# Loading the heads of the next attention group in one run instead of one head per unit

**Profiler page.** How to read it: one execution, slowest core, us unless ns; L and a number is a source line. 1 busy time by engine, 2 the same in 40 slices (tenths; PEclk the granted TensorE clock), 3 DMA queues, 4 the chain that set the end, 5 groups by cost and what they waited for, 6 DMA issues and landing times.

```text
span 1697.2 us, 24567 instructions
## 1 busy us (share of the span) xinstructions
PE 1570.4 (93%) x9238; PEld 1168.7 (69%) x9238; DVE 1135.0 (67%) x1758; ACT 906.3 (53%) x1672; POOL 341.7 (20%) x326
## 2 busy tenths in 40 slices
PE   6999999999899896799999899899999999999986
PEld 5565555666566663667799687698777788876654
DVE  7877755888688875824472873883775873546777
ACT  5233236887688774545552475552576633553453
POOL 1424533554433330020001110012100002000100
PEclk9999999999999997799999999999999999999998
DMA  9657567888888856456667666477676566665642
GB/s 358 222 199 297 182 171 229 257 244 238 244 217 220 204 150 242 162 175 223 218 198 222 230 229 231 143 243 220 230 238 225 197 214 199 234 195 181 224 180 99
DMA packets 129370, 364.29 MB, mean 215 GB/s; under 512 B 15954, under 2 KB 45266, under 8 KB 113892
## 3 DMA queue, kind: packets, MB, share of 16 engines
q1 hardware_dynamic: 128964, 362.59, 66.4%
q10 hardware_dynamic: 288, 0.13, 0.0%
HBM read 276.55 MB, written 86.11 MB: 214 GB/s over the span
## 4 chain that ended last, share of the span: by engine, by line
PE 71%; DVE 12%; ACT 7%; DMA 5%; issue 3%; SPq 2%; POOL 1%; DVEq 0%; ACTq 0%
PE ps L1609 20%; PE ps L1621 7%; PE ps L548 6%; PE ps L1041 4%; PE ps L1634 4%; PE ps L1028 4%; PE ps L1064 3%; PE ps L1524 3%; PE ps L1552 3%; PE ps L1579 3%; PE ps L1567 3%; PE ps L1509 3%; ACT a_p L1143 2%; DMA a_k<-qk_split 2%; SPq L259 2%
## 5 line engine op out<-in xcount | busy, mean ns | idle before, releaser
L1609 PE MATMUL ps<-m_y_split,m_win 128*128 128x512 f32 x1536 | 389.2, 407 | 8.3 <-issue 7.8
L1609 PEld LDWEIGHTS ps<-m_y_split,m_win 128*128 128x128 f32 x1536 | 287.8, 191 | 78.8 <-issue 14.0
L1085 DVE TENSOR_REDUCE a_negmax<-ps 128x1 f32<-128x640 f32 (+7 forms) x176 | 180.8, 1027 | 74.1 <-PE ps L1031 73.0
L1143 ACT ACTIVATE a_p<-ps,a_negmax 128x128 f32<-128x128 f32 (+7 forms) x256 | 188.7, 749 | 32.2 <-DVE a_negmax L1085 29.8
L1621 PE MATMUL ps<-m_wods,m_y_split 128*128 128x316 f32 x768 | 177.5, 319 | 0.9 <-DVE m_hT L1806 0.9
L1041 PE MATMUL ps<-ident,a_p 128*128 128x128 f32 x1152 | 161.3, 280 | 1.4 <-DVE a_pT L1098 1.2
L1028 PE MATMUL ps<-a_k,a_q 128*128 128x512 f32 (+3 forms) x384 | 127.1, 408 | 28.3 <-ACT a_p L1143 15.3
L1844 ACT ACTIVATE m_turned<-ps 128x512 f32<-128x512 f32 x128 | 74.7, 595 | 132.3 <-PE ps L1509 122.6
L1041 PEld LDWEIGHTS ps<-ident,a_p 128*128 128x128 f32 x1152 | 126.8, 144 | 3.7 <-DVE a_pT L1098 2.2
L1621 PEld LDWEIGHTS ps<-m_wods,m_y_split 128*128 128x128 f32 x768 | 126.1, 189 | 3.8 <-issue 2.4
L1193 POOL TENSOR_SCALAR a_w_two<-a_w_raw 128x512 fp32r<-128x512 f32 (+1 forms) x64 | 80.4, 1256 | 195.0 <-DMA a_w_raw<-in_mlp_inT 105.4
(11 more groups left out here) (217 smaller groups left out, 2948.4 us busy)
## 6 DMA issues: line engine op xcount, KB each, us to landing
m_win<-mlp_in_split SPq DMA_DIRECT2D x128, 512.0 KB, 4.2
m_wods<-mlp_out_split SPq DMA_DIRECT2D x96, 316.0 KB, 3.3
m_wod<-in_wod1T SPq DMA_DIRECT2D x64, 316.0 KB, 2.9
p_xT<-in_xT SPq DMA_DIRECT2D x16, 1024.0 KB, 9.4
p_x<-in_x SPq DMA_DIRECT2D x16, 1024.0 KB, 10.5
a_q<-qk_split SPq DMA_DIRECT2D x64, 256.0 KB, 6.9
a_k<-qk_split SPq DMA_DIRECT2D x128, 128.0 KB, 6.9
mlp_in_split<-a_w_two SPq DMA_DIRECT2D x32, 512.0 KB, 3.5
```

Of the source, the lines that this page charges most:

```text
L1085: V.tensor_reduce(negmax[:, n % 4, 0:len(units[n][3])], by_head(n, score_banks(n)), AX_X, ALU.max, negate=True).then_inc(max_ready, 1)
L1143: m = S.activation(dst[:, j, :], src[:, j, :], ACT.Exp, bias=negmax[:, n % 4, j:j + 1], accum_out=rsum[:, si % 2, q * 4 + hh:q * 4 + hh + 1])
L1609: m = nc.tensor.matmul(bank_of("m", blk, step), win[s][:, wl, ic, :], y[k], start=(ic == 0 and p3 == 0), stop=(ic == HCH - 1 and p3 == 2))
```

**Timings so far.**

- time, median of 3: 1698.98 us (1698.97 to 1700.97)
- profiled execution: 1698.97 us, span 1697.2 us
- PE busy: 1570.4 us, 93%
- DVE busy: 1135.0 us, 67%
- ACT busy: 906.3 us, 53%
- POOL busy: 341.7 us, 20%
- DMA read and written: 276.55 MB and 86.11 MB, 214 GB/s over the span
- attention on TensorE: about 270 to 635 us
- chain that ended last: PE 71%, DVE 12%, ACT 7%, DMA 5%, SyncE's queue 2%

**Task.**

```python
q = rope(q, pos); k = rope(k, pos)
scores = jnp.einsum('bqhd,bkhd->bhqk', q, k) / np.sqrt(HD).astype(np.float32)
scores = jnp.where(mask, scores, jnp.float32(-1e+30))      # causal
p = jax.nn.softmax(scores, axis=-1)
o = jnp.einsum('bhqk,bkhd->bqhd', p, v)
...
gate = jnp.einsum('bli,oi->blo', g_in, mlp_in_w[0])        # weights split beside the attention
up = jnp.einsum('bli,oi->blo', u_in, mlp_in_w[1])
```

**Patch.** Before, SyncE issued the loads of the next group's four heads at units 2, 3, 4 and 5 of the first set, one head at each, and the values after the fourth. Now all four heads and the values are issued at unit 3. A head is two transfers of 256 KB and four of 128 KB. The stores of the output and the weight pieces keep their units. Where a piece falls on unit 2, the old order put it behind the first head, and the new one puts it ahead of all four; where one falls on unit 3 or 4, it now follows all four. By `pieces_at`, a piece falls on unit 2 in groups 0, 2, 4 and 6, on unit 3 in group 1 and on unit 4 in groups 3 and 5.

```diff
             load_raw(0)
             for n, (si, u) in enumerate(beside):
-                if n < NU and si % 3 == 0 and u in (2, 3, 4, 5) and sets[si][0] + 1 < fours:
+                if n < NU and si % 3 == 0 and u == 3 and sets[si][0] + 1 < fours:
                     f4 = sets[si][0] + 1
-                    load_head(4 * f4 + u - 2)
-                    if u == 5:
-                        load_v(f4)
+                    for h in range(4):
+                        load_head(4 * f4 + h)
+                    load_v(f4)
                 if si and u == n_units[si] - 1:
                     store_o(si - 1)
                 for u in pieces_at(n):
                     if u:
                         store_two(u - 1)
                     load_raw(u + 1)
```

**Predicted.** The prediction took the last heads' landing, behind SyncE's fixed order, as bounding the attention: 3.2 + 2 + 2 - 3 = 4.2 us later, about 3.5 us reaching the end. So 1699 + 3.5 = 1702.5 us, range 1694 to 1709 us.

**Outcome.** The edit cost 0.61% of the run time.

| | before | after |
|---|---|---|
| time, median | 1701.57 us (1698.97 to 1703.86, 6 runs) | 1712.40 us (1707.98 to 1715.47, 6 runs) |
| ratio | 1 | 1.0061, 95% interval 1.0043 to 1.0080 |
| profiled execution | 1698.97 us, span 1697.2 us | 1711.99 us, span 1710.2 us |
| last output of the attention (VectorE, `a_oT`) starts at | 635.29 us | 648.02 us |

The change made the kernel slower by 0.61%, 10.4 us. (The ratio and its interval are estimated from the single runs, and "slower by" is the ratio times the time before. It is not quite the difference of the medians, 10.8 us here; the same holds for the experiments.) Between the two profiled executions the last output of the attention is 12.7 us later and the span 13.0 us longer: nearly all of it is there before the MLP starts, and within 0.3 us nothing came or went behind it.

What follows compares the result with a forecast made beforehand.

Steps and rivals of the forecast that it cites:

- the direction: Whole kernel: slower was held likeliest, chance 0.47, against 0.33 for no change and 0.20 for faster.
- What sets the end: Attention: the landing of the last group of heads, keys at 583.3 us, sets its end; all that follows moves with it.
- A piece ahead of the first head costs: SyncE's queue, even groups: waiting for GpSimd's piece before issuing heads loses 3.2 us at group 0, 2 us at 2 and 4.
- One microsecond back for each odd group: SyncE's queue, groups 1, 3 and 5: the piece goes behind heads it used to precede, giving 1 us back for each.
- nothing at group 6: SyncE's queue at group 6: the weight piece now ahead of the first head was to cost nothing.
- A part of the lateness is absorbed: End of the kernel: about 3.5 of 4.2 us reach it, since the queue has small slack left between the groups.
- The way to the faster side: Attention: groups 4 and 6 landing earlier removes TensorE waits, GpSimd's waits absorb lost issue time; about 1693 us, faster chance 0.20.

**Why the direction was right and the size was not.**

**Main cause.** The change took the weight piece out from among the four heads of each group. SyncE issues heads and weight pieces in one order, and a piece can be stored only when GpSimd has split it, which in turn needs the raw piece landed. While heads are issued, a piece's step (store, raw load, split) runs beside them and costs little more than its issue: the runs of heads became only 1.5 us shorter without it. With none among the heads, one more step per group has to be waited for between the groups: until the last group's values were issued, SyncE's waits for GpSimd rose from 93.4 us in 30 to 106.9 us in 36, the last group's values were issued 11.8 us later, and the attention ended 12.7 us later. The kernel lost 10.4 us (ratio 1.0061). With the heads still in one run, but one piece issued inside it, the ratio was 1.0014 (0.9995 to 1.0033); with two pieces inside it, 0.9942. So neither the dense run of transfers nor its place at unit 3 is to blame; the loss comes and goes with the pieces inside. That each piece costs the same isn't shown: with the change in groups 0, 2, 4 and 6 alone the ratio was 1.0067 (1.0044 to 1.0091), in groups 1, 3 and 5 alone 1.0013 (0.9997 to 1.0029), and with all heads at unit 2, which takes the piece out too but puts none ahead of the heads, 1.0035 (1.0014 to 1.0056). Why the even groups weigh so much more stays open in part.

**What sets the end: right.** The prediction took the landing of the last group's keys as the end of the attention. It moved by 13.2 us and the attention's end by 12.7 us, and in six kernels in which TensorE waited for these keys the last output came 59.1 to 61.4 us after the issue of the last values, wherever that stood between 574 and 587 us.

**A piece ahead of the first head costs: right at group 0, near in size elsewhere.** The prediction gave 3.2 us at group 0 and 2 us each at groups 2 and 4. The values of group 0 were issued 4.1 us later, of which 0.9 us was an earlier offset, so 3.1 us. From the values of one group to those of the next, groups 2 and 4 lost 2.9 and 2.5 us. That these two are near is partly luck: with the change in the even groups alone they were -1.0 and 1.4 us, so they also hold what the odd groups left behind.

**One microsecond back for each odd group, and nothing at group 6: wrong.** These are the terms that failed, and they failed together. The prediction took it that a piece issued behind the heads only makes the heads earlier, and put group 6 at nothing without giving a reason. Inside the odd groups the heads do come earlier: groups 1 and 5 came 1.0 and 0.6 us nearer to their predecessors, group 3 lost 0.3 us, so 1.3 us in all instead of 3. But a piece left for afterwards has its raw load issued behind all four heads: at group 5 GpSimd stood 20.89 us for it, instead of 13.80 and 5.79 us with a split between them. The stretch to the next group's first head, which now holds this piece and the next group's own, became 4.3 to 5.3 us longer behind each odd group. At group 6 its own piece cost nothing to wait for, since ten small constants were issued ahead of it, but the stretch behind group 5 made its values fall back by 3.6 us. With the change in the odd groups alone the ratio was 1.0013 (0.9997 to 1.0029): no gain.

The steps on record (3.1 - 1.0 + 2.9 + 0.3 + 2.5 - 0.6 + 3.6) give 10.8 us instead of 4.2. Of the missing 6.6 us, 3.6 are group 6, 1.7 the odd groups, and 1.3 the under-sized groups 0, 2 and 4. Another 2.6 us of the forecast time is no error of the mechanism: it started from 1699 us, and over six runs the kernel before takes 1701.57.

**A part of the lateness is absorbed: wrong.** The prediction let 3.5 of 4.2 us through. The queue had no slack to give: the last values were issued 11.8 us later and the attention ended 12.7 us later. TensorE waited 19.5 us for keys instead of 11.1 us (8.4 us more), its start was 0.9 us late, and for the same products of the attention it was busy 338.4 instead of 334.8 us, 3.6 us more. This last part is its clock, which the prediction had left out. In the windows of the changed kernel (columns: stretch, PE, PEld, DVE, ACT, POOL busy, PEclk, DMA share, GB/s):

```profile
400.00:404.00 4.00, 0.40 (x2) 0.26 (x2) 0.00 (x0) 0.00 (x0) 0.00 (x0) 0.91 1.11 257
404.00:408.00 4.00, 3.41 (x17) 3.13 (x17) 1.38 (x2) 1.06 (x4) 0.00 (x0) 0.50 0.91 357
408.00:412.00 4.00, 3.25 (x20) 2.73 (x18) 3.31 (x5) 2.63 (x12) 3.67 (x3) 0.74 0.06 24
412.00:416.00 4.00, 3.23 (x31) 2.08 (x31) 2.96 (x6) 3.08 (x12) 2.93 (x3) 1.00 0.98 326
```

After waits of 1.75 and 4.05 us for the keys the granted clock is 0.50, the 1.2 GHz level, in the next stretch, and it is back at 1.00 from 412 us. The kernel before waited 1.95 us at this place and kept 1.00:

```profile
404.00:408.00 4.00, 3.41 (x33) 2.17 (x34) 3.67 (x7) 2.90 (x11) 3.83 (x4) 1.00 0.41 135
```

Both were busy for 3.41 us here, one with 17 products and one with 33. Part of that is the mix of products, but the same form, scores of 128 x 256, took 562 ns each here and 364 ns in the kernel before from 399 to 403 us. The kernel before had such a fall too, behind its wait of 5.55 us (0.50 from 449 to 453 us). The Trainium skill, "TensorE: Matmul & The Clock Gate", section "Part 1: The HAM clock gate", says that the throttled state is the default and that activity releases it. The trace agrees: the clock falls to 0.50 behind the waits and returns to 1.00 while TensorE works on.

**The way to the faster side: wrong.** The prediction let the lost issue time vanish into GpSimd's waits for its raw pieces. These waits were not slack but the pace itself: GpSimd idles for raw pieces because SyncE issues them late (of the 20.89 us at group 5, 12.2 us passed before the raw load was issued), and SyncE is late because it waits for GpSimd.

**What to carry to other kernels.**

When one queue carries both urgent loads and a background chain with a round trip (load, work on another engine, store), count how many round trips run in the shadow of other issues, not only the time an issue takes. Long runs of issues are where a step of such a chain is cheapest; taking the step out made the run 1.5 us shorter here, and the way to the next run 4.3 to 5.3 us longer where two steps gathered. Check first whether that queue is late against the engines it feeds: if it is, and the last landing sets the end, the losses of the groups add up.

**What was not expected of the hardware.**

With the heads issued in one run, GpSimd stood 20.89 us for one raw piece, though its own work on such a piece is under 2 us. Of this, 12.2 us passed before SyncE had come to issue the load, and 8.7 us from there to the split, behind 4.5 MB of heads and values; the median such load lands in 3.4 us. And moving ten small constants away from in front of the last heads brought the first of these only 2.0 us earlier, though issuing the constants had taken 4.1 us.
